# Normalisations and bank copies of a fused post-norm transformer kernel move from VectorE to ScalarE

**Trace summary.** How to read it: one execution, slowest core, us unless ns; L and a number is a source line. 1 busy time by engine, 2 the same in 40 slices (tenths; PEclk the granted TensorE clock), 3 DMA queues, 4 the chain that set the end, 5 groups by cost and what they waited for, 6 DMA issues and landing times. The chain is left out here.

```text
span 3340.4 us, 58408 instructions
## 1 busy us (share of the span) xinstructions
PE 3030.7 (91%) x15506; PEld 2346.8 (70%) x15506; DVE 2579.8 (77%) x6756; ACT 1489.5 (45%) x3606; POOL 1478.4 (44%) x2063
## 2 busy tenths in 40 slices
PE   5889888888876649999999999999999999999996
PEld 3555555555543338888888888888888888888884
DVE  4566677776865358888888888888888888888886
ACT  2445454454554224444444444444444444444444
POOL 0213233333333225545555555555555454555546
PEclk8999999999997669999999999999999999999998
DMA  3222112122100040111111010111101011011102
GB/s 98 86 65 70 48 61 85 41 69 81 31 26 23 26 180 26 38 54 38 38 54 38 25 66 25 38 46 45 38 25 66 26 37 66 25 38 54 38 30 70
DMA packets 61577, 169.67 MB, mean 51 GB/s; under 512 B 12432, under 2 KB 26128, under 8 KB 50704
## 3 DMA queue, kind: packets, MB, share of 16 engines
q1 hardware_dynamic: 61456, 168.28, 14.5%
HBM read 132.06 MB, written 35.65 MB: 50 GB/s over the span
## 5 line engine op out<-in xcount | busy, mean ns | idle before, releaser
L1551 PE MATMUL psB<-whl,cT 128*128 128x512 f32 x3120 | 777.1, 397 | 1.9 <-DVE cT L1498 0.9
L1551 PE MATMUL psB<-whl,xhlB 128*128 128x512 f32 x3072 | 745.6, 391 | 2.1 <-DVE part L1429 2.1
L1551 PEld LDWEIGHTS psB<-whl,cT 128*128 128x128 f32 x3120 | 579.0, 188 | 141.2 <-DVE vacc L1433 6.2
L1551 PEld LDWEIGHTS psB<-whl,xhlB 128*128 128x128 f32 x3072 | 577.1, 188 | 130.5 <-DVE part L1429 3.4
L1361 ACT ACTIVATE weighted<-psB,go 128x256 f32<-128x256 f32 x1040 | 431.2, 470 | 376.8 <-PE psB L1551 370.3
L1315 POOL TENSOR_TENSOR total<-weighted 128x256 f32<-128x256 f32 x260 | 192.3, 739 | 857.5 <-ACT weighted L1361 824.1
L1433 DVE SCALAR_TENSOR_TENSOR vacc<-psB,gs,vacc 128x128 f32<-128x128 f32 x1536 | 435.5, 342 | 41.9 <-PE psB L1551 41.1
L688 DVE TENSOR_REDUCE nmx<-psA 128x1 f32<-128x128 f32 (+3 forms) x512 | 246.0, 485 | 277.2 <-PE psA L957 274.5
L1315 POOL TENSOR_TENSOR total<-total,weighted 128x256 f32<-128x256 f32 x520 | 400.9, 771 | 69.1 <-ACT weighted L1361 37.5
L449 POOL TENSOR_SCALAR_AFFINE_SELECT pT<-pT 128x256 f32<-128x256 f32 x256 | 108.4, 424 | 455.5 <-ACT pT L535 454.8
L535 ACT ACTIVATE pT<-psA 128x384 f32<-128x384 f32 (+1 forms) x384 | 199.3, 525 | 205.4 <-PE psA L980 164.1
(11 more groups left out here) (188 smaller groups left out, 5050.9 us busy)
## 6 DMA issues: line engine op xcount, KB each, us to landing
xhlB<-routed_input SPq DMA_DIRECT2D x65, 1024.0 KB, 4.8
stage<-in_wf SPq DMA_DIRECT2D x8, 2304.0 KB, 9.4
split_heads<-raw SPq DMA_DIRECT2D x32, 512.0 KB, 2.8
q<-split_heads SPq DMA_DIRECT2D x192, 64.0 KB, 2.2
k<-split_heads SPq DMA_DIRECT2D x192, 64.0 KB, 2.3
routed_input<-xhl SPq DMA_DIRECT2D x8, 1024.0 KB, 3.9
x_in<-in_x SPq DMA_DIRECT2D x8, 512.0 KB, 4.1
x<-in_x SPq DMA_DIRECT2D x8, 512.0 KB, 4.5
```

The lines of the kernel that those rows point to most:

```text
L1551: last = mm(out, stationary(s), moving(m), start=(k == 0), stop=(k == n - 1))
```

**Old kernel.**

- median of 3 runs: 3347.59 us (3343.68 to 3350.34)
- profiled execution, own time: 3342.15 us
- its span in the profile: 3340.4 us
- mean granted TensorE clock: 0.956 of full speed
- busy over the span: PE, DVE, ACT, POOL: 91%, 77%, 45%, 44%

**Computes.**

```python
x = layernorm(x + attention0(x))   # 16 heads of 16, causal; its output is itself normalised, with gamma and beta
x = layernorm(x + x @ ternary(W).T * scale)
x = layernorm(x + attention1(x))   # 16 query heads, 4 key/value heads, rotary, window of 128
x = layernorm(x + experts(x))      # 8 heads x 8 experts, top 2 of each, with full attention
# layernorm: (x - mean) / sqrt(var + 1e-5) over the 256 channels, without weights
```

**Modification.** No place number changes; the named constants (`VAR_AT`, `ROOT_AT`, `X1_AT` and so on) have the values that the expressions before had. What changes is the engine of four kinds of work. The three plain normalisations (`x1`, `x2`, `x3`; four tiles each per batch) are ScalarE's, as `scale * x + bias` with a bias `shift = -mean * rstd` that GpSimd computes with two more operations per root. The second transposed block of each pair (`tTm[:, 1]`, `tTe[:, 1]`), the second half of the turned queries (`q1[:, HG:]`) and the weighted values of the second attention (`oT1`) are copied by ScalarE in place of VectorE. Shortened:

```diff
+        LO1_AT, T1_AT, S1_AT, AV1_AT, OT1_AT, ON1_AT = 2, (4, 6, 8), 10, (16, 20), 22, 24
+        VAR_AT, ROOT_AT = (109, 115, 134), (110, 117, 135)
+        VAR4_AT, ROOT4_AT = 244, 245
+        X1_AT, X2_AT, X3_AT = 119, 137, 247
 # GpSimd
+            def root(ready, count, steps, mv_, ve_, nmean_, rstd_, shift_, done):
                 pool.wait_ge(ready, count)
                 g_.tensor_tensor(out=ve_[:], in0=mv_[:, :, 1], in1=eps[:], op=ALU.add).then_inc(root_step, 1)
-                pool.wait_ge(root_step, steps)
-                g_.tensor_tensor(out=rstd_[:], in0=ve_[:], in1=mhalf[:], op=ALU.pow).then_inc(done, 1)
+                g_.tensor_tensor(out=nmean_[:], in0=zero[:], in1=mv_[:, :, 0], op=ALU.subtract).then_inc(root_step, 1)
+                pool.wait_ge(root_step, 3 * steps - 1)
+                g_.tensor_tensor(out=rstd_[:], in0=ve_[:], in1=mhalf[:], op=ALU.pow).then_inc(root_step, 1)
+                pool.wait_ge(root_step, 3 * steps)
+                g_.tensor_tensor(out=shift_[:], in0=nmean_[:], in1=rstd_[:], op=ALU.mult).then_inc(done, 1)
 # ScalarE, middle
                 for n, at in enumerate(TURNS_AT):
-                    if r == at[0] + 1:
-                        act.wait_ge(tr_ps, 6 * b + 2 * n + 1)
-                        a.activation(tTm[:, 0, :], ps[:, MIDB, :], ACT.Copy).then_inc(tr_sb, 1)
+                    for k in range(DK):
+                        if r == at[k] + 1:
+                            act.wait_ge(tr_ps, 6 * b + 2 * n + k + 1)
+                            a.activation(tTm[:, k, :], ps[:, MIDB, :], ACT.Copy).then_inc(tr_sb, 1)
+                for t in range(NT):
+                    if r == X1_AT + t // 2:
+                        act.wait_ge(rstd_ready, 3 * b + 2)
+                        a.activation(x1[:, t, :], z[:, t, :], ACT.Identity, bias=shift[:, t:t + 1],
+                                     scale=rstd[:, t:t + 1]).then_inc(x1_ready, 1)
+                    if r == X2_AT + t // 2:
...
 # ScalarE, window
+                    for n, at in enumerate(T1_AT):
+                        if c == at + 1:
+                            act.wait_ge(t1_ps, 3 * (NT * b + t) + n + 1)
+                            if n == 0 and NT * b + t:
+                                act.wait_ge(s1_ps, STEPS1 * b + FIRST1[t])
+                            to = k1[:, t % 2] if n == 2 else q1[:, n * HG:(n + 1) * HG, :]
+                            a.activation(to, ps[:, SCB, :].rearrange("p (j q) -> p j q", q=P), ACT.Copy).then_inc(t1_a, 1)
+                    if c == OT1_AT:
+                        act.wait_ge(av1_ps, 7 * b + 2 * t + 1)
+                        if NT * b + t:
+                            act.wait_ge(on1_ps, NT * b + t)
+                        a.activation(oT1[:], ps[:, WVB, :], ACT.Copy).then_inc(ot1_ready, 1)
 # ScalarE, late: tTe[:, k, :] at at[k] + 1 for both k, and x3 from X3_AT, in the same way
 # VectorE: the counterparts are gone
-                    if r == OUT_READ_AT[3] + 11 + t // 2:
-                        dve.wait_ge(rstd_ready, 3 * b + 2)
-                        v.tensor_scalar(out=x1[:, t, :], in0=z[:, t, :], scalar1=mv[:, t, 0:1], scalar2=rstd[:, t:t + 1],
-                                        op0=ALU.subtract, op1=ALU.mult).then_inc(x1_ready, 1)
-                    if c == 7:
-                        dve.wait_ge(t1_ps, 3 * count + 2)
-                        if count:
-                            dve.wait_ge(s1_ps, STEPS1 * b + FIRST1[t])
-                        v.tensor_copy(q1[:, HG:, :], ps[:, SCB, :].rearrange("p (j q) -> p j q", q=P)).then_inc(t1_d, 1)
-                    if c == 22:
...
-                        v.tensor_copy(oT1[:], ps[:, WVB, :]).then_inc(ot1_ready, 1)
 # TensorE, window
-                            read[SCB] = [(t1_d, count + 1)] if n == 1 else [(t1_a, 2 * count + 1 + n // 2)]
+                            read[SCB] = [(t1_a, 3 * count + n + 1)]
```

More of the change, by code:

```diff
@@ L113, in first_layers @@
         rstd = sb("rstd", [P, NT])
+        nmean = sb("nmean", [P, NT])
+        shift = sb("shift", [P, NT])
+        nmean4 = sb("nmean4", [P, NT])
+        shift4 = sb("shift4", [P, NT])
+        zero = sb("zero", [P, NT])
         qkv = sb("qkv", [P, NT, QKV])
@@ L203, in first_layers @@
         t1_a = sem("t1_a")
-        t1_d = sem("t1_d")
         s1_ps = sem("s1_ps")
@@ L257, in first_layers @@
         WIN_AT, WIN_STEP = 158, 16
+        LO1_AT, T1_AT, S1_AT, AV1_AT, OT1_AT, ON1_AT = 2, (4, 6, 8), 10, (16, 20), 22, 24
         LATE_AT = ((233, 235), (250, 252))
         PROJ_AT, PROJ_READ_AT = (238, 239, 241, 242), (240, 240, 243, 243)
-        LOGIT_AT = 262
+        VAR_AT, ROOT_AT = (109, 115, 134), (110, 117, 135)
+        CENTRE_AT, ADDED_AT = 110, 113
+        VAR4_AT, ROOT4_AT = 244, 245
+        X1_AT, X2_AT, X3_AT = 119, 137, 247
+        LOGIT_AT, HI_AT = 262, 254
         GATES_AT, GATES_STEP = 268, 2
@@ L338, in results_out @@
                     sp.dma_start(dram["x3"][b], x3[:].rearrange("p t d -> p (t d)")).then_inc(x3_stored, 16)
-                if r == LATE_AT[1][1] + 4:
+                if r == HI_AT + 2:
                     sp.wait_ge(xhi_ready, b + 1)
@@ L430, in _ @@
             g_.memset(tri, 0.0).then_inc(const_p, 1)
-            pool.wait_ge(const_p, 3)
+            g_.memset(zero[:], 0.0).then_inc(const_p, 1)
+            pool.wait_ge(const_p, 4)
             g_.affine_select(out=tri[:, P:2 * P], in_=tri[:, P:2 * P], compare_op=ALU.is_ge, fill=MASKED, base=0,
@@ L450, in causal @@
                                      pattern=[[0, 2], [1, P]], channel_multiplier=-1).then_inc(sel_ready, 1)
-            def root(ready, count, steps, mv_, ve_, rstd_, done):
+            def root(ready, count, steps, mv_, ve_, nmean_, rstd_, shift_, done):
                 pool.wait_ge(ready, count)
                 g_.tensor_tensor(out=ve_[:], in0=mv_[:, :, 1], in1=eps[:], op=ALU.add).then_inc(root_step, 1)
-                pool.wait_ge(root_step, steps)
-                g_.tensor_tensor(out=rstd_[:], in0=ve_[:], in1=mhalf[:], op=ALU.pow).then_inc(done, 1)
+                g_.tensor_tensor(out=nmean_[:], in0=zero[:], in1=mv_[:, :, 0], op=ALU.subtract).then_inc(root_step, 1)
[3 more added lines that the diff above has]
+                g_.tensor_tensor(out=shift_[:], in0=nmean_[:], in1=rstd_[:], op=ALU.mult).then_inc(done, 1)
             roots = [0]
@@ L464, in middle @@
                                      op=ALU.add).then_inc(beta_ready, 1)
-                for n, at in enumerate((OUT_READ_AT[3] + 2, OUT_READ_AT[3] + 9, FFN_READ_AT[3] + 2)):
+                for n, at in enumerate(ROOT_AT):
                     if r == at:
                         roots[0] += 1
-                        root(var_ready, 3 * b + n + 1, roots[0], mv, ve, rstd, rstd_ready)
+                        root(var_ready, 3 * b + n + 1, roots[0], mv, ve, nmean, rstd, shift, rstd_ready)
             def window(b, r):
                 for t in range(NT):
-                    k = r - WIN_AT - WIN_STEP * t - 12
+                    k = r - WIN_AT - WIN_STEP * t - S1_AT - 2
                     if 0 <= k < (2 * KV if t else KV):
@@ L484, in late @@
             def late(b, r):
-                if r == PROJ_READ_AT[3] + 2:
+                if r == ROOT4_AT:
                     roots[0] += 1
-                    root(var4_ready, b + 1, roots[0], mv4, ve4, rstd4, rstd4_ready)
+                    root(var4_ready, b + 1, roots[0], mv4, ve4, nmean4, rstd4, shift4, rstd4_ready)
                 for part in POOL_PARTS:
@@ L546, in middle @@
                 for n, at in enumerate(TURNS_AT):
-                    if r == at[0] + 1:
-                        act.wait_ge(tr_ps, 6 * b + 2 * n + 1)
-                        a.activation(tTm[:, 0, :], ps[:, MIDB, :], ACT.Copy).then_inc(tr_sb, 1)
+                    for k in range(DK):
[8 more added lines that the diff above has]
+                    if r == X2_AT + t // 2:
+                        act.wait_ge(rstd_ready, 3 * b + 3)
+                        if b >= 2:
+                            act.wait_ge(z4_ready, NT * (b - 2) + t + 1)
+                        a.activation(x2[b % 2][:, t, :], z[:, t, :], ACT.Identity, bias=shift[:, t:t + 1],
+                                     scale=rstd[:, t:t + 1]).then_inc(x2_ready, 1)
                 for t, at in enumerate(QKV_AT):
@@ L587, in window @@
                         a.activation(v1aug[:, t, :, 0:HD], qkv[:, t, QK:QKV].rearrange("p (g d) -> p g d", g=KV), ACT.Copy).then_inc(v1_ready, 1)
-                    if c == 5:
-                        act.wait_ge(t1_ps, 3 * (NT * b + t) + 1)
-                        if NT * b + t:
[L591 to L596, removed]
+                    for n, at in enumerate(T1_AT):
[7 more added lines that the diff above has]
+                        act.wait_ge(av1_ps, 7 * b + 2 * t + 1)
+                        if NT * b + t:
+                            act.wait_ge(on1_ps, NT * b + t)
```

(53 more changed lines are left out.)

**After the run.** Change in run time: -0.26%.

| | before | after |
|---|---|---|
| median | 3344.86 us (18 runs, 3341.03 to 3350.34) | 3335.61 us (18 runs, 3327.15 to 3345.5) |
| profiled execution, span | 3342.15, 3340.4 us | 3345.16, 3343.4 us |
| mean granted clock in it | 0.956 | 0.950 |

The ratio is 0.9974, 95% interval 0.9966 to 0.9982: 9 us faster. The time fell as forecast in direction and lies inside the stated range, but the gain is a quarter of the 35 us.

What follows compares the result with a forecast made beforehand. TensorE was taken as the fullest engine of the pipelined first stage, otherwise mostly waiting in order for banks to be read out. 26 plus 14 minus 5 gave 35 us, so 3312 us, 8 times in 10 between 3283 and 3341.

Steps and rivals of the forecast that it cites:

- The turned queries: First stage: TensorE's 30.0 us wait for VectorE's copy of the queries' second half; 26 us taken away by ScalarE copying.
- A lighter VectorE: First stage: less VectorE work cuts TensorE's 22.8 us on maxima and 18.7 on low halves by a third, 14 us.
- ScalarE has room: First stage: ScalarE goes from 51% to about 62%; second attention's exponentials come later around places 236, 253 and copies, minus 5.
- The other side that it named: ScalarE stands at normalisations for GpSimd's root and shift, 0.5 to 1 us at each of 24 groups: 3362 us; slower 0.09.
- the two places of slack: GpSimd's longer chain for two roots, two tiny operations more each, hides in two places, with no cost in the sum.

**Why the prediction missed.**

The prediction was 3312 us, a gain of 35; the kernel took 3335.6, a gain of 9. The direction was right and the time lies inside the stated range (3283 to 3341); the size was missed by 26 us. The main cause of what was measured: the change is two changes that work against each other. The bank copies alone took the kernel to 3306.8 us, a gain of 36 to 38, and the normalisations on ScalarE gave about 29 of it back; by themselves, without the copies, they made the kernel 31.8 us slower (3377.3 us).

**The turned queries: right.** The prediction read off that TensorE waited 30.0 us for a copy that VectorE made behind its maximum, and took 26 of it away. In the change that wait is gone, with 3.6 us left for ScalarE's copies, and with this copy alone moved the kernel gained 28.7 us (3316.8). The other nine copies gave some 9 us more, for which the prediction had no term.

**A lighter VectorE, 14 us: partly right.** It was to cut TensorE's waits for the first attention's maxima and for the low halves of its queries and keys by a third, 7.6 and 6.2 us. The maxima's fell from 22.8 to 13.0 us, 9.8; the low halves' stayed at 18.8: by the program VectorE first needs ScalarE's high half there. But this relief comes with the normalisations, which cost more on ScalarE than it is worth: with all copies and no normalisation moved the maxima's wait was 21.2 us and the kernel was the fastest of all, and with x3 alone given back to VectorE that wait stayed as low as in the change and the kernel was 20 us faster.

**ScalarE has room, minus 5 us: the step that failed.** The prediction forecast ScalarE's busy share well (62%; it was 61.59 in one 100 us window) and put the whole cost at 5 us, as later exponentials of the second attention around the copies and the late phase. The copies cost no such thing: with them alone moved the wait for these exponentials was 50.4 us, against 51.4 before. The twelve normalisations per batch, which it put at nothing beyond this, are what cost. TensorE's waits for ScalarE's two kinds of exponential and the row maxima rose by some 35 us in all: 51.4 to 61.4 for the second attention, 2.7 to 28.0 for the first one's exponentials and maxima. A mean share over a batch says nothing on one place. ScalarE is also the engine that empties the score banks, in order, and TensorE waits on each. x1 and x3 stand 128 places apart, a multiple of the 64 between batches, so their eight tiles of 0.59 us fell into the same two places of about 2 us each, and TensorE waited 1.67 and 1.98 us per batch for an exponential behind them. With x1 and x3 moved one place each, so that they no longer meet, these waits fell from 17.1 to 10.7 us while the pipeline is full.

**How the 29 us divide.** In the stage that the change edits, TensorE is idle for 233.9 us with everything moved and for 210.5 with the copies alone: 23.4 of the 29 us. The other 6 are in the expert stage, whose code is the same. With x3 alone put back on VectorE the change took 3315.5 us, so 20 us hang on x3 and the other 9 on x1 and x2. Of these 20, TensorE's idle time accounts for 14.3: about 7 while the pipeline is full, 6 while it drains (the last batches finish and no new one starts), the rest while it fills; the expert stage was 3.7 us shorter. With x3 put back for the last three batches only, those that run when the pipeline drains, the kernel took 3324.0 us (3319 to 3333 by its interval), about 12 of the 20; of these 4.9 are idle time of TensorE in the drain and 6.3 are the expert stage. Moving x1 and x3 to different places saved 11.7 us of idle time, yet the median fell by only 3.4, as the matmuls took longer at a lower clock (in the drain 187.0 us against 181.0, at its lower level for 180 us against 169).

**Why x3 costs little alone.** x3 moved without x1, x2 and the copies cost 2.4 us, at the edge of its interval. There, as VectorE had less to do, TensorE's waits for maxima fell from 23.6 to 15.0 us, which is most of the 10.1 us by which its waits for ScalarE rose. With x1 and x2 gone already the maxima's wait stood at 13.8 us and x3 lowered it no further, while the waits for ScalarE rose by 15 to 16 us.

**The other side that it named.** ScalarE standing at a normalisation until GpSimd's root and shift are done was named as the way to 3362 us. While the pipeline is full that wait is nearly absent, as forecast with the two places of slack. In the drain ScalarE waited 12.7 us for x3's shift, but 10.5 of these are one wait of the last batch, when no exponential is left behind it. That leaves 2.2 us in two waits; behind the longer one, 1.54 us and the four tiles' 2.07, an exponential started 2.9 us after its scores were ready, and TensorE's wait was 3.53 us where it had been 0.69. So a small term for the drain was missing. That the normalisations alone reached 3377.3 us, beyond this rival's price, does not bear it out: the cost came mostly by the queue of tiles in front of the exponentials and by the clock, and not by waiting for GpSimd.

**What stays open.** The drain of the change is 10.1 us longer than with x3 of the last three batches put back: 4.9 us are TensorE idle, 5.2 are its matmuls taking longer, with the clock at its lower level for 20 us more. The Trainium skill, "TensorE: Matmul & The Clock Gate", section "Terms", puts the price of throttled time at that time multiplied by the share of pulses held back. By that page, as an estimate, 20 us at half rate would be 10 us; the measured 5.2 is about half of it. TensorE is idle for 39% of that drain (113 of 289 us), where a lower clock can cost nothing, which may be why; no run isolates it. How much of each kernel's time is the clock's own doing, and why the expert stage came out 6 us longer, is open too.

**What to carry to other kernels.**

Price a move between engines at the places where it lands, modulo the period of the pipeline, and not by the engine's mean share: two pieces of work that are a whole number of periods apart run at the same moment. An engine that empties the banks on which TensorE waits should take short reads of banks, which free something at once, and not trains of work that frees nothing there or waits for a third engine. Compare the idle time of the engine that sets the pace, and not only the length of a stretch, when the clock differs between traces. Look at the drain by itself, and try the parts of a bundled change one by one: here one sixth of the moved work (four of the 25 pieces moved per batch) carried three quarters of the best gain.

**What the runs showed of the hardware that was not expected.**

- The granted clock differs between executions of one kernel. In the two traces of the change, the last 256 maxima took 489.2 us with 53 us at the lower level, and 480.8 us with 27 us at it, while the waits were the same row by row (61.4 and 61.4 for `p1T`). A single trace of such a stage is good to some 8 us.
- The expert stage, whose code is the same in all kernels, took 2120.5 to 2121.5 us in the three traces with all moves on ScalarE, and 2115.2 to 2118.6 us in the seven others. In the three, TensorE waited 6.4 to 6.7 us for VectorE's `vacc`, in three pieces of up to 2.4 us; in x3 alone 5.3 us; in the other six 0.9 us or less. In all ten traces VectorE stands still for 3.0 to 3.4 us three times in this stage, some 520 us apart, with nothing to wait for that the profile shows. In the three traces, and in x3 alone, a second standstill follows each of these, of 1.9 to 2.1 us (1.2 to 1.4 in x3 alone), and the waits for `vacc` come right behind. That is some 6 us of the change's shortfall outside the stage that it edits. No run isolated what makes them; normalisations alone and x3 of the last three batches on VectorE, with most of the same work on ScalarE, don't have them.
- The same tile, 128x256 in fp32 with two operands per partition, is equally dear on average, 0.59 us on ScalarE and 0.57 to 0.607 on VectorE, so moving it saved nothing in itself. But VectorE's time for it depends on its company: two of x1 took 1.32 us from 538.24 us on in the kernel before, while GpSimd ran its masks back to back (538.28 to 540.60), and 0.72 us from 541.52 on, while GpSimd stood still (540.60 to 542.33). In the drain four took 1.38 us on VectorE and 2.07 on ScalarE. That GpSimd is what slows VectorE here is read off the coincidence; no run isolates it.
